# Splitting the weighted edge rows into two fp32r parts and making the node masks on ScalarE, in the fused stage of a graph network kernel

**Profiler page.** The page is one execution under the profiler, slowest core; times in us unless marked ns, Lnnn a source line. Parts: engine busy times, 40 slices in busy tenths (PEclk is TensorE's granted clock), DMA queues, the critical chain, the costliest instruction groups (busy, mean ns, idle before and its releaser), DMA issues. The chain is left out here.

```text
span 7938.0 us, 122116 instructions
## 1 busy us (share of the span) xinstructions
PE 5365.6 (68%) x32110; PEld 4743.2 (60%) x32111; DVE 4427.7 (56%) x11426; ACT 1815.2 (23%) x4248; POOL 4099.9 (52%) x4036
## 2 busy tenths in 40 slices
PE   5258988888888888898874444444444444444787
PEld 4248888888888888888863333333333333333787
DVE  6347777777777777777753333333333333333666
ACT  3103333333333333333330000000000000000454
POOL 1455556555555655555526555555555555554111
PEclk9569999999999999999987666666666666666899
DMA  7544444444444444444423333333333222232221
GB/s 215 141 110 129 126 126 130 133 116 130 130 122 127 134 123 124 132 128 124 129 56 97 97 93 92 93 96 93 93 91 91 87 85 86 86 87 73 99 84 47
DMA packets 655813, 863.93 MB, mean 109 GB/s; under 512 B 284223, under 2 KB 464145, under 8 KB 654755
## 3 DMA queue, kind: packets, MB, share of 16 engines
q0 software_dynamic: 183296, 501.40, 22.7%
q1 hardware_dynamic: 441004, 321.15, 14.5%
q10 hardware_dynamic: 31094, 35.88, 1.3%
HBM read 753.54 MB, written 155.36 MB: 114 GB/s over the span
## 5 line engine op out<-in xcount | busy, mean ns | idle before, releaser
L1258 POOL DMA_INDIRECT m_ring<-tab_a,m_src x1764 | 1951.8, 1106 | 1389.2 <-DMA m_dstb<-dst_p 819.1
L1869 POOL DMA_INDIRECT eb_rows<-tab_b,eb_src x1568 | 1541.6, 983 | 483.1 <-issue 477.4
L2040 PE MATMUL eb_acc<-eb_rows,eb_S 128*128 128x257 f32 x3528 | 1138.9, 475 | 469.5 <-issue 207.6
L2040 PEld LDWEIGHTS eb_acc<-eb_rows,eb_S 128*128 128x128 f32 x3528 | 808.7, 240 | 668.1 <-issue 530.8
L1555 PE MATMUL m_acc<-m_V,m_S 128*128 128x264 f32 x3528 | 926.2, 411 | 6.8 <-issue 6.4
L1555 PEld LDWEIGHTS m_acc<-m_V,m_S 128*128 128x128 f32 x3528 | 692.4, 205 | 119.9 <-issue 10.5
L2077 PE MATMUL r_ps_c<-roh,tri 128*128 128x8 bf16 x98 | 16.3, 166 | 1078.3 <-issue 646.3
L538 DVE TENSOR_TENSOR mh_low<-mh_full,mh_high 128x512 fp32r<-128x512 f32 x784 | 542.1, 691 | 313.4 <-ACT mh_full L1683 227.7
L1670 ACT ACTIVATE mh_full<-m_ps,bn_b,bn_s 128x256 f32<-128x256 f32 x784 | 399.9, 561 | 1232.0 <-DVE mh_low L538 596.4
L2077 PEld LDWEIGHTS r_ps_c<-roh,tri 128*128 128x128 bf16 x98 | 10.2, 104 | 1101.7 <-issue 1101.7
L1683 ACT ACTIVATE mh_high<-m_ps,bn_b,bn_s 128x256 fp32r<-128x256 f32 x784 | 441.5, 563 | 949.0 <-PE m_ps L550 540.2
(11 more groups left out here) (347 smaller groups left out, 11617.1 us busy)
## 6 DMA issues: line engine op xcount, KB each, us to landing
m_dstb<-dst_p SPq DMA_DIRECT2D x196, 320.0 KB
m_dstb<-dst_p SPq DMA_DIRECT2D x196, 256.0 KB
buf<-empty SPq DMA_DIRECT2D x49, 771.0 KB
m_ring<-tab_a,m_src POOLq DMA_INDIRECT x1764
eb_rows<-tab_b,eb_src POOLq DMA_INDIRECT x1568
xw_stage<-in_L_ffn_w_dram ACTq DMA_DIRECT2D x16, 1024.0 KB
over<-b_blank SPq DMA_DIRECT2D x9, 1452.0 KB
mOV<-over SPq DMA_DIRECT2D x49, 264.0 KB
```

What stands on the lines that cost most here:

```text
L1258: gp.indirect_dma_start(out=ring[:, j, :], out_offset=None, in_=scratch["tab_a"], in_offset=bass.IndirectOffsetOnAxis(ap=src[:, j:j + 1], ...
L1869: gp.indirect_dma_start(out=rows_[par][:, to, 0:D], out_offset=None, in_=scratch["tab_b"], in_offset=bass.IndirectOffsetOnAxis(ap=index[:, ...
L2040: return nc.tensor.matmul(ps_acc[par][:, 0:NR], S[par][:, j, :], rows_[par][:, j, :], start=start, stop=False)
```

**Timings so far.**

| what | value |
|---|---|
| time, median of 3 runs | 7921.35 us (7902.33 to 7924.9) |
| profiled execution: its time, its span | 7939.73 us, 7938.0 us |
| busy share of the span: PE, DVE, ACT, POOL | 68%, 56%, 23%, 52% |
| fused stage, fifth to nineteenth of 40 slices | PE 8, DVE 7, ACT 3, PEclk 9 (tenths) |
| fp32 sum, L1555: instructions, busy | 3528, 926.2 us |
| weighting, L1341: instructions, mean | 392, 1359 ns |
| mask by node, L1306: instructions, mean | 392, 1038 ns |
| ScalarE copy of 128x512, L1690: mean | 617 ns |

**Reference program.**

```python
# L0 attention: h = layernorm(x) @ W, 8 heads of 32
edge_attn_exp = exp(leaky_relu(attn_src[:, src] + attn_dst[:, dst]) - max)
attn_sum = segment_sum(edge_attn_exp.T, dst)
out = segment_sum(edge_attn_exp / attn_sum[dst] * h[:, src], dst) + x
# L0 mixture: every expert on every node
w = softmax(mean(x) @ Wr + br)
h = relu(bn(x @ W1[e] + b1)); h = relu(bn(h @ W2[e] + b2))
y = sum_e w[e] * (h @ Wo[e] + bo[e])
```

**Change tried.** The weighted rows are written back over the gathered ones. ScalarE copies them to an fp32r high part, and VectorE takes the difference as the low part. `m_S` becomes fp32r, with two buffers of one slot each where it had one of a whole tile, and is built in its own slot instead of two slots ahead. The sum takes two fp32r products for one in fp32. The mask by node moves from one compare on VectorE to two passes on ScalarE: `relu(1 - (dst - node)^2)`. Some buffers are shared to make room, and with them two loads and waits move.

```diff
-    S = sbuf(ctx, "m_S", [P, WT, P])
+    S = [sbuf(ctx, f"m_S{i}", [P, QUARTERS[i], P], F32R) for i in pair]
-    V = [sbuf(ctx, f"m_V{i}", [P, QUARTERS[i], NA]) for i in pair]
+    V = [Split(sbuf, ctx, f"m_V{i}", [P, QUARTERS[i], NA]) for i in pair]
-    XL = sbuf(ctx, "mXL", [P, GM, D])
-    XL2 = sbuf(ctx, "mXM", [P, GM, D])
+    XL = OV[:, :, 0:D]
+    XL2 = XF
...
# SyncE, staging of a slot's indices
-                at_least(sp, V_ok, s.a - 3)
+                at_least(sp, V_low, s.a - 3)
+                hold(sp, passed)
+                at_least(sp, S_ok, s.a - 3)
...
-                    if e == 4 and after and not (isinstance(q.n, int) and q.n + 2 >= Q):
+                    if e == 6 and after and not (isinstance(q.n, int) and q.n + 2 >= Q):
                         load(q.next().next())
...
# VectorE
-            def build_ST(s):
-                    for x in (node_no, node_col):
-                        nc.vector.tensor_scalar(x[s.par][:, :], x[s.par][:, :], float(2 * P), None, ADD).then_inc(nodes_ok, 1)
-                nc.vector.tensor_scalar(
-                    ST[s.side][:, 0:s.size, :], dstb[s.side][:, 0:s.size * P].rearrange("q (p c) -> q c p", c=s.size),
-                    node_col[s.par][:, :], None, ALU.is_equal).then_inc(ST_ok, 1)
...
             def build_S(s):
-                at_least(v, summed, s.a - 3)
+                at_least(v, summed, s.a - 1)
...
             def weigh(s):
-                nc.vector.tensor_tensor(to[:, 0:size, D:NA], f[:, 0:size, 0:H], f[:, 0:size, H:2 * H], MAX).then_inc(w_ok, 1)
+                nc.vector.tensor_tensor(got[:, :, D:NA], f[:, 0:size, 0:H], f[:, 0:size, H:2 * H], MAX).then_inc(w_ok, 1)
                 nc.vector.tensor_tensor(
-                    to[:, 0:size, 0:D].rearrange("p t (h o) -> p t h o", h=H),
                     got[:, :, 0:D].rearrange("p t (h o) -> p t h o", h=H),
-                    to[:, 0:size, D:NA].rearrange("p t (h x) -> p t h x", x=1).to_broadcast([P, size, H, HD]),
+                    got[:, :, 0:D].rearrange("p t (h o) -> p t h o", h=H),
+                    got[:, :, D:NA].rearrange("p t (h x) -> p t h x", x=1).to_broadcast([P, size, H, HD]),
                     MUL).then_inc(V_ok, 1)
+
+            def low_V(s):
+                v.wait_ge(V_high, s.a + 1)
+                hold(v, passed)
+                V[s.side].lower(nc, ring[:, s.first:s.first + s.size, 0:NA], slice(0, s.size)).then_inc(V_low, 1)
...
                 for e in range(NX):
-                    build_ST(Slot(q, e + 2))
+                    low_V(Slot(q, e - 1))
                     if e:
                         low_h2(q, e - 1)
                         low_h1(q, e)
...
                     weigh(Slot(q, e))
                     if e:
-                        build_S(Slot(q, e + 2))
+                        build_S(Slot(q, e))
...
# TensorE
             def sum_up(s):
-                pe.wait_ge(V_ok, s.a + 1)
+                pe.wait_ge(V_low, s.a + 1)
                 for j in range(s.size):
-                    last_i = nc.tensor.matmul(ps_acc[s.par][:, 0:NA], S[:, s.first + j, :], V[s.side][:, j, :],
-                                              start=s.first + j == 0, stop=s.first + j == WT - 1)
+                    for i, part in enumerate(reversed(V[s.side].at(j))):
+                        last_i = nc.tensor.matmul(ps_acc[s.par][:, 0:NA], S[s.side][:, j, :], part,
+                                                  start=s.first + j + i == 0, stop=i == 1 and s.first + j == WT - 1)
...
# ScalarE
+            def mask(at):
+                s.wait_ge(staged[at.c], at.n * 48 + 48)
+                at_least(s, E_ok, at.a - 1)
+                hold(s, passed)
+                to = ST[at.side][:, 0:size, :]
+                nc.scalar.activation(to, dstb[at.side][:, 0:size * P].rearrange("q (p c) -> q c p", c=size), ACT.Square,
+                                     bias=here[at.par][:, :]).then_inc(sq_ok, 1)
+                s.wait_ge(sq_ok, at.a + 1)
+                hold(s, passed)
+                nc.scalar.activation(to, to, ACT.Relu, bias=ones[:, :], scale=-1.0).then_inc(ST_ok, 1)
+
+            def high_V(at):
+                s.wait_ge(V_ok, at.a + 1)
+                at_least(s, summed, at.a - 1)
+                hold(s, passed)
+                nc.scalar.copy(V[at.side].at(slice(0, at.size))[0], ring[:, at.first:at.first + at.size, 0:NA]).then_inc(V_high, 1)
...
             def copy_turned(q, to, full, ready, done):
                 s.wait_ge(ready, q.n + 1)
+                if not (isinstance(q.n, int) and q.n < 2):
+                    s.wait_ge(x2_out[q.par], q.half * 32 + 32)
+                    hold(s, passed)
...
             def body(q, before, after):
                 for e in range(NX):
                     if e + 1 < NX:
                         relu1(q, e + 1)
+                    mask(Slot(q, e + 2))
                     if e == 7 and after:
                         exps(q.next())
+                    high_V(Slot(q, e))
                     relu2(q, e)
```

More of the change, by code:

```diff
@@ L1120, in attend_mix @@
     ST = [sbuf(ctx, f"m_ST{i}", [P, QUARTERS[i], P]) for i in pair]
-    V = [sbuf(ctx, f"m_V{i}", [P, QUARTERS[i], NA]) for i in pair]
+    V = [Split(sbuf, ctx, f"m_V{i}", [P, QUARTERS[i], NA]) for i in pair]
     f = sbuf(ctx, "m_f", [P, big, 2 * H])
     node_no = [sbuf(ctx, f"m_nodes{i}", [P, P]) for i in pair]
-    col_i = sbuf(ctx, "m_col_i", [P, 1], I32)
-    node_col = [sbuf(ctx, f"m_col{i}", [P, 1]) for i in pair]
+    col_i = sbuf(ctx, "m_col_i", [P, NT], I32)
+    ones = sbuf(ctx, "m_ones", [P, 1])
+    here = [sbuf(ctx, f"m_here{i}", [P, 1]) for i in pair]
     U = sbuf(ctx, "mU", [P, GM, NA])
@@ L1140, in attend_mix @@
     wg = [sbuf(ctx, f"mwg{i}", [P, GM, NX]) for i in pair]
-    wT = [sbuf(ctx, f"mwT{i}", [NX, GM, P]) for i in pair]
+    wT = sbuf(ctx, "mwT", [NX, GM, P])
     st = [sbuf(ctx, f"mst{i}", [P, GM, 6]) for i in pair]
@@ L1167, in attend_mix @@
     passed, filled = map(s_, ("passed", "filled"))
+    here_ok, sq_ok, V_high, V_low = map(s_, ("here_ok", "sq_ok", "V_high", "V_low"))
     h1_high, XT_low, h1_low, h2_low = map(s_, ("h1_high", "XT_low", "h1_low", "h2_low"))
@@ L1207, in load @@
                 hold(sp, passed)
-                at_least(sp, over_ok, q.n)
+                at_least(sp, T_ok, q.n)
                 hold(sp, passed)
@@ L1248, in _ @@
             gp.memset(mhalf[:, :], -0.5).then_inc(const, 1)
-            gp.iota(col_i[:, :], [[P, 1]], base=0, channel_multiplier=1).then_inc(const, 1)
-            gp.wait_ge(const, 2)
+            gp.iota(col_i[:, :], [[-P, NT]], base=0, channel_multiplier=-1).then_inc(const, 1)
+            gp.memset(ones[:, :], 1.0).then_inc(const, 1)
+            gp.wait_ge(const, 3)
             def gather(s):
@@ L1288, in _, with build_S @@
                 nc.vector.tensor_scalar(node_no[par][:, :], k["iota"][:, :], float((par - 2) * P), None, ADD).then_inc(nodes_ok, 1)
-            v.wait_ge(const, 2)
-            for par in pair:
-                nc.vector.tensor_scalar(node_col[par][:, :], col_i[:, :], float((par - 2) * P), None, ADD).then_inc(nodes_ok, 1)
-            def build_ST(s):
+            def build_S(s):
                 if not s.exists:
@@ L1297, in build_ST @@
                 if s.c == 0:
-                    v.wait_ge(nodes_ok, s.n * 2 + 4)
+                    v.wait_ge(nodes_ok, s.n + 2)
                     hold(v, passed)
-                    for x in (node_no, node_col):
-                        nc.vector.tensor_scalar(x[s.par][:, :], x[s.par][:, :], float(2 * P), None, ADD).then_inc(nodes_ok, 1)
-                    v.wait_ge(nodes_ok, s.n * 2 + 6)
+                    nc.vector.tensor_scalar(node_no[s.par][:, :], node_no[s.par][:, :], float(2 * P), None, ADD).then_inc(nodes_ok, 1)
+                    v.wait_ge(nodes_ok, s.n + 3)
+                    hold(v, passed)
                 v.wait_ge(staged[s.c], s.n * 48 + 48)
-                at_least(v, E_ok, s.a - 1)
-                hold(v, passed)
-                nc.vector.tensor_scalar(
-                    ST[s.side][:, 0:s.size, :], dstb[s.side][:, 0:s.size * P].rearrange("q (p c) -> q c p", c=s.size),
-                    node_col[s.par][:, :], None, ALU.is_equal).then_inc(ST_ok, 1)
-            def build_S(s):
-                if not s.exists:
-                    return
-                at_least(v, summed, s.a - 3)
+                at_least(v, summed, s.a - 1)
                 hold(v, passed)
                 nc.vector.tensor_tensor(
-                    S[:, s.first:s.first + s.size, :],
+                    S[s.side][:, 0:s.size, :],
                     node_no[s.par][:, :].rearrange("p (x n) -> p x n", x=1).to_broadcast([P, s.size, P]),
@@ L1334, in weigh @@
                 v.wait_ge(f_ok, s.a + 1)
-                at_least(v, summed, s.a - 1)
                 hold(v, passed)
-                to = V[s.side]
```

(52 more changed lines are left out.)

**Estimate beforehand.** In the fused stage VectorE was to bound five to six slots of a group, TensorE those around its end. +1.9 and -2.8 us net about -0.9 us in 49 groups, -45 us: 7,880 us, range 7,770 to 8,030.

**Outcome.** The kernel now needs 2.2% more time.

| | before | after |
|---|---|---|
| time, median of 8 runs | 7922.28 us | 8097.24 us (8066.76 to 8112.33) |
| profiled execution: span | 7938.0 us | 8067.4 us |

The change makes the kernel 2.2% slower: the ratio is 1.0219, 95% interval 1.0199 to 1.0239. The forecast was 7,880 us and a gain.

What follows compares the result with a forecast made beforehand.

Steps and rivals of the forecast that it cites:

- ScalarE has room for the new passes: Fused stage: ScalarE, a third busy, has room for two mask passes and one copy, though these stand between its relus.
- ScalarE's added work: Fused stage, each slot: two mask passes and one copy, about 2.7 us, by ScalarE's 0.62 us for 512 columns.
- TensorE's price for the two fp32r products: Weighted sums: two products of 264 columns take about 0.245 us against 0.406 for one fp32 sum, saving 0.73 a slot.
- TensorE's shorter sums: Slots around a group's end: two to three sums on TensorE's path at -0.73 us, some at the lower clock, -2.8 us.
- VectorE's added 0.36 us a slot: Six VectorE-bound slots a group: low part about 1.39 us in, mask 1.03 out; less 0.3 for dropped node column, +1.9 us.
- The way in which it could end slower: Fused stage: ScalarE's copy holds back the second relu, VectorE sets all 392 slots, +141 us, 8,060 us; slower had chance 0.34.

**Why the prediction was wrong.**

The kernel went from 7922 to 8097 us (ratio 1.0219, 1.0199 to 1.0239), and 7,880 us with a range of 7,770 to 8,030 had been forecast. The fused stage works in groups of two tiles, each with eight slots of edges and eight experts. The main cause is the order of ScalarE's instructions at the border of two groups. In the first slot of a group the new mask passes and the high copy stand between the first relu of expert 1 and the second relu of expert 0, at a place where VectorE waits for the copy and then for that relu. The starts of the two relus lay 1.72 us apart on average before the change, and 4.44 after it. With the mask and the copy of that one slot moved ahead of the first relu, into time in which ScalarE stood idle, and nothing else touched, they are 1.73 us apart, and the ratio fell to 1.0039 (1.0020 to 1.0059): 1.8 of the 2.2 points. Call a step the time from one expert's second relu to the next expert's: the step over the border fell from 16.4 to 13.8 us; it was 12.9 before the change.

A group got 3.3 us longer, and 2.9 of these went with that edit. What is left is the balance of two larger items: the five steps behind the border are still 5.0 us longer than before the change, and the three at the group's end 4.7 us shorter. The forecast had 1.9 us of loss on VectorE and 2.8 of gain on TensorE in their place. Both were too small, and that they nearly cancel is luck.

- **ScalarE has room for the new passes, being a third busy, though they stand between its two relus.** This is the step that failed: the sum of the forecast put no wait on it. The engine did have room, 34% busy before and 65% after, but room on average is not room at the place. At a border in the middle of the stage it idled 4.9 and 2.3 us, and then did 3.6 us of new work while VectorE stood idle. With the mask on ScalarE alone, the sums in fp32 and VectorE only 63% busy, the kernel was still at 1.0071 (1.0037 to 1.0105), and the border step 2.7 us longer than before the change.
- **ScalarE's added work, forecast at 2.7 us a slot.** Too small: 3.3 us by the rows (0.62 us for 512 columns, from which it was worked out, gives 2.8). The square pass reads int32 at a stride of five or four elements and takes 1.52 and 1.23 us, 1.7 to 1.8 times the relu pass of the same size behind it (0.83 and 0.72).
- **TensorE's price for the two fp32r products that replace one in fp32.** Right: 0.122 us a product forecast and measured, 2.03 us down to 1.22 for five columns.
- **TensorE's shorter sums, forecast to be worth 2.8 us a group around its end.** Two to three sums at 0.73 us are 1.5 to 2.2; the rest was put on the lower clock, with no row for it. Not refuted, nor seen apart from the rest. The three steps at the group's end got 2.0 us shorter together. The two ahead of the border won 5.5 and the border lost 3.5, but a long wait moved between these steps before the change already, so a part of this win may stand in the border's loss. Leaving out one of the two products brought 1.0 point back from the changed kernel, about 80 of 215 us, with room for 30 to 130, so a part of TensorE's time does count.
- **VectorE's added 0.36 us a slot, forecast to cost 1.9 us a group in slots where it runs without a gap.** The difference of the prices was right (1.395 us for the low part of the weighted rows, 1.038 for the mask that left), but the five steps behind the border lost 5.2 us. VectorE did not run without a gap there: before the change it stood idle in 5.5 of their 38.7 us. Leaving the low part out took 3.1 of the 5.2 away, and 1.9 came back in a later step. VectorE also waits for the roots of the layer norms now, 106 us in 3000 of the stage, because GpSimd makes them behind gathers that start later. How much of that is on the path stays open: moving the roots ahead of the gathers made GpSimd wait 477 us for VectorE, and the ratio 1.0474 (1.0431 to 1.0518).
- **The way in which it could end slower: the copy holds back the second relu, and VectorE, now longer, sets all slots, 8,060 us.** The copy did hold it back, together with the mask. But VectorE did not set all slots: without the low part, 547 us of VectorE's work less, the kernel gained only 1.3 points, about 100 us, and stood at 1.0090 (1.0057 to 1.0122). That 8,060 lies near 8,097 is luck.

Still open: the last 0.4 points; what the five steps behind the border lose beyond the low part; and how much of the gain at the group's end is TensorE's shorter sums. The long waits before the change, which the profile puts down to "remote" or "issue", were not explained by any run here. Nor was the later staging of the edges' indices tried by itself: it now waits for the low part, and GpSimd's wait for the indices grew from 697 to 866 us in 3000 of the stage.

**What to carry to other kernels.**

Before work is given to an engine that is a third busy, find in its timeline the place where the others wait for it, and put the new instructions into the idle time ahead of it. Here the order in one slot of eight was worth 1.8 points of 2.2, and the average of the stage did not show it. A saving on an engine that takes turns with two others need not show in full: about 80 us of 215 came back here when one product was left out.

**What the runs showed of the hardware.**

- VectorE's mask compare took 1.38 us for 640 int32 read at a stride of five elements and 0.68 us for 512 at a stride of four: twice the time for a quarter more. The Trainium skill, "SBUF — State Buffer" (Door 1: The DMA port swizzle), gives lines of 16 bytes, with four fp32 as how far an access can stride for free. VectorE's two numbers agree with that; ScalarE's below do not show it, as it was slow at four already.
- ScalarE took 1.23 us for the read at a stride of four and 0.72 us for the same number of plain fp32. The Trainium skill, "ScalarE: Activation LUTs" (What ACT_TABLE_LOAD costs), gives 280 ns and 0.833 ns an element for an activation whose bias is a pointer operand; worked out from these figures, the estimate is 706 ns for 512 and 813 for 640. The relu pass agrees (723 and 830 ns), the square pass on strided int32 does not (1232 and 1524), and here the measurement decides. Whether the stride or the int32 is to blame was not separated.
- TensorE's granted clock from 700 to 3700 us was 0.95 before, 0.90 after and 0.92 with the mask and the copy of each group's first slot moved ahead of the relu, with TensorE 89%, 81% and 83% busy. At the lower of its two levels, 1.2 GHz, a product of 264 columns took 0.22 us from start to start instead of 0.12. These two stretches of the changed kernel's sums show it, the first at a granted clock of 0.50 (2009 to 2010 us), the second at 1.00 (2035 to 2037 us):

```profile
2009.15 0.42 PE L1550 MATMUL m_acc<-m_V_low,m_S 128*128 128x264 f32 x1
2009.37 0.42 PE L1550 MATMUL m_acc<-m_V_high,m_S 128*128 128x264 f32 x1
...
2035.51 0.29 PE L1550 MATMUL m_acc<-m_V_high,m_S 128*128 128x264 f32 x1
2035.64 0.28 PE L1550 MATMUL m_acc<-m_V_low,m_S 128*128 128x264 f32 x1
```
